# Flamingo layers for 32 sequences on one core: norms placed inside the cross attentions, weights loaded earlier, bias of the last feed-forward on VectorE

## The chip, the cores and the metric

One Trainium2 chip, one core. The metric is the device time of one execution in microseconds. The three runs of the kernel before took 2238.89, 2241.2 and 2230.48 us; their median is 2238.89 us.

## What is computed

Two layers of a gated transformer over x of 32 sequences, 56 tokens each, 128 channels. Each layer is a cross attention to 1500 context rows per sequence (16 heads of 8 channels, the first layer with a mask) and a feed-forward, each behind a layer norm and a tanh gate:

```python
x = x + tanh(g_xattn[0]) * L0_xattn(layernorm(x), ctx, ctx, mask, ...)
x = x + tanh(g_ffn[0])   * L0_ffn(layernorm(x), ...)
x = x + tanh(g_xattn[1]) * L1_xattn(layernorm(x), ctx, ctx, ...)
x = x + tanh(g_ffn[1])   * L1_ffn(layernorm(x), ...)

def L1_ffn(x, Wr, W1, b1, W2, b2):
    top_scores, top_idx = top_k(x.mean(axis=1) @ Wr, 2)       # 2 of 8 experts for each sequence
    weights = softmax(top_scores)
    h = einsum('btd,bkdf->bktf', x, W1[top_idx]) + b1[top_idx][:, :, None, :]   # f = 512
    h = gelu(h, approximate=False)
    y = einsum('bktf,bkfd->bktd', h, W2[top_idx]) + b2[top_idx][:, :, None, :]
    return einsum('bk,bktd->btd', weights, y)
```

L0_ffn is a causal self attention with rotary positions and a latent key and value, and a mixture of 8 experts with a shared one.

## The kernel before

Channels lie on the 128 partitions and the 1792 tokens along the free axis, in 4 chunks of 448 (`chunks_of`). `XT` holds x, `XN` the normalised x, `UPD` what the next gate adds, `HN` a second normalised copy. The program is a row of phases. Each is a block with its own semaphores and ends with their clearing and a barrier of all engines, so nothing of a phase runs beside the next one: load (L215), norm (L102), cross attention (L253), norm, self attention, RMS norm (L932), mixture of experts, norm, cross attention, norm, last feed-forward (L1187). Weights of a phase are loaded by SyncE in the norm ahead of it (`load_next`, L94).

**Norm.** Means come from a matmul with a constant matrix (L163), the deviations go to `dev` (VectorE, L202), ScalarE squares them (L175), small matmuls give the variances (L152), then square root (L177), reciprocal (L189) and a diagonal for each chunk (L192); a matmul spreads it over the partitions (L158) and VectorE multiplies (L206).

**Cross attention.** Scores need more than bf16, so queries and keys are split into three bf16 parts each. The opening does this for all queries and for the keys of the first sequence. Queries: matmul (L694), bias and scale into `UPD` (L910), first part by ScalarE (L810), remainder by VectorE (L915), second part (L816), third part (L922). SyncE stacks the parts with 12 DMAs (L415 for part 0, L427 for parts 1 and 2) into `qstack`. Keys: three matmuls of 500 columns (L518), first part by ScalarE (L739), remainder by VectorE (L868), second and third part by GpSimd (L471, L473). SyncE packs them into `kpack` with 6 DMAs for each half of the heads (L408), next to ones that it copies there (L418). GpSimd begins with memsets (L456 to L463); in the first layer it also turns the mask into penalties (`make_pen0` L487, `make_mask` L480), and VectorE finds live rows (L875, L876) once all stacks have landed. Matmuls with `qsel` place the stacked queries (L542), ScalarE unpacks them (L754), and the first row scores (L565) start. They need the first half of `kpack`. Then 32 batches follow in a loop written out by hand, in which keys, row maxima, exponentials and weighted sums of three neighbouring batches interleave. The queries' parts lie in the space of `kpack`'s second slot until they are stacked. Each engine runs its own list in order; a semaphore wait stops all that stands behind it on that engine.

**Last feed-forward.** Routing: pooled x (L1404), logits (L1305), the two best experts (L1409, L1410). For each sequence b, VectorE copies the two experts' `w1` (L1418), ScalarE their `w2` (L1387), each with the expert's number read from `where`. TensorE: `up` (L1323 with the weights, L1325 with the bias through the one-hot `chosen` and the three bf16 parts `b1p`, which GpSimd makes in L1288 to L1298), `turn` (transposes, L1333), `down` (L1343), `join` (L1350). ScalarE applies the Gelu between `up` and `turn` (L1395); VectorE takes the turned values (L1444), scales (L1457) and adds to x (L1464). TensorE's loop runs `up(b)`, `turn(b-1)`, `down(b-2)`, `join(b-3)`.

## Time and profile before

| | us |
|---|---|
| median of the runs | 2238.89 |
| the profiled execution | 2238.41 |
| its span in the profile | 2236.2 |
| load phase, first norm and first opening, to the first row scores | 57.29 |
| phase of the second norm ahead of a cross attention, and its opening, to the first row scores | 42.1 |
| last feed-forward, from 2113.4 | 122.8 |

| engine | busy us | share of the span |
|---|---|---|
| TensorE (matmul) | 2083.7 | 93% |
| VectorE | 1563.1 | 70% |
| ScalarE | 1327.1 | 59% |
| GpSimd | 834.0 | 37% |

Times are microseconds from the span's start. In the rows PE is TensorE's matmul, PEld its weight load, DVE VectorE, ACT ScalarE, POOL GpSimd, SPq and ACTq the instruction queues of SyncE and ScalarE; L12 is line 12 of the kernel. "idle before" is the time the engine waited ahead of the row, with what released it.

### The profile page before, as it was taken

Reading aid. Unit: us, or ns where it says so; the run is one execution under the profiler, and the core shown is the slowest. Engines: PE = TensorE matmul, PEld = TensorE weight load, DVE = VectorE, ACT = ScalarE, POOL = GpSimd, SP = SyncE. Lnnn points to the kernel's source line nnn. Section 1 sums busy time; section 2 is a strip of 40 time slices with the busy share of each in tenths; the row PEclk is TensorE's granted clock in tenths of the full one; section 3 lists DMA queues with packets and bytes.
Section 4 is the critical chain, followed back from the end, with each engine's and each line's share of the span. In section 5 each row is a group of like instructions: output and inputs, shape, how many; then the busy total and the mean of one; then the engine's idle time right before and its main releaser. Section 6 shows DMA issues by size and latency. Waiting matters only on the chain. (4 is left out here: it accounts for less than half of the span.)

```text
span 2236.2 us, 76552 instructions
## 1 busy us (share of the span) xinstructions
PE 2083.7 (93%) x30372; PEld 1493.8 (67%) x30374; DVE 1563.1 (70%) x4571; ACT 1327.1 (59%) x2326; POOL 834.0 (37%) x709
## 2 busy tenths in 40 slices
PE   4999999999999999979979689999999999999699
PEld 2677777777777777758865257766776776677455
DVE  3677777777777777747744577777777777777467
ACT  2566666666666666632333257767776777677354
POOL 5555555555555555305532223222222322221100
PEclk7999999999999999989988899999999999999799
DMA  5666555555655556310000364554455445544200
GB/s 150 160 151 150 148 147 144 145 146 148 148 145 147 148 147 145 82 35 1 0 19 0 91 147 112 139 139 113 114 141 136 112 119 142 120 122 99 77 8 12
DMA packets 88403, 248.76 MB, mean 111 GB/s; under 512 B 17680, under 2 KB 20152, under 8 KB 87888
## 3 DMA queue, kind: packets, MB, share of 16 engines
q1 hardware_dynamic: 79504, 198.66, 37.0%
q10 hardware_dynamic: 8640, 46.08, 7.0%
q8 instruction: 231, 3.78, 0.7%
q14 instruction: 28, 0.23, 0.0%
HBM read 90.48 MB, written 0.92 MB: 41 GB/s over the span
## 5 line engine op out<-in xcount | busy, mean ns | idle before, releaser
L843 DVE CUSTOM_DVE_ANT_0 p_scratch<-p_row_ps,p_maskb 128x500 f32<-128x500 f32 x768 | 503.3, 674 | 221.6 <-issue 214.3
L845 DVE TENSOR_REDUCE p_mxp<-p_row_ps 128x1 f32<-128x500 f32 x768 | 497.1, 674 | 168.6 <-PE p_row_ps L565 166.2
L588 PEld LDWEIGHTS p_sT_ps<-p_qpack,p_kpack 128*128 128x128 bf16 (+1 forms) x6144 | 439.9, 100 | 219.2 <-issue 62.5
L565 PE MATMUL p_row_ps<-p_kpack,p_qpack 128*128 128x500 bf16 x1536 | 527.2, 381 | 37.6 <-DVE p_mxp L845 14.1
L588 PE MATMUL p_sT_ps<-p_qpack,p_kpack 128*128 128x112 bf16 (+1 forms) x6144 | 547.5, 213 | 6.4 <-ACT p_qpack L761 1.6
L729 ACT ACTIVATE p_pT<-p_sT_ps 128x896 f32<-128x896 f32 x512 | 468.9, 916 | 59.6 <-PE p_sT_ps L588 51.7
L471 POOL TENSOR_TENSOR p_kpart<-p_krest,p_zero 128x500 bf16<-128x500 f32 x192 | 197.0, 1026 | 609.6 <-DVE p_krest L868 609.6
L604 PE MATMUL p_pv_ps<-p_pT,p_vx 128*32 128x112 f32 (+1 forms) x12288 | 405.9, 263 | 6.1 <-issue 5.0
L604 PEld LDWEIGHTS p_pv_ps<-p_pT,p_vx 128*32 128x32 f32 (+1 forms) x12288 | 286.1, 109 | 42.4 <-issue 6.2
L584 PE MATMUL p_sT_ps<-p_pen,identb 128*128 128x448 bf16 (+2 forms) x1024 | 284.3, 306 | 3.0 <-ACT p_qpack L761 1.2
L731 ACT ACTIVATE p_pT<-p_sT_ps 128x448 f32<-128x448 f32 x512 | 278.2, 543 | 0.0
L748 ACT ACTIVATE p_vx<-p_m_ps 128x512 f32<-128x512 f32 x192 | 114.7, 597 | 202.1 <-PE p_m_ps L524 202.1
L473 POOL TENSOR_TENSOR p_kpart<-p_krest,p_kpart 128x500 bf16<-128x500 f32 x192 | 219.2, 1142 | 15.0
L565 PEld LDWEIGHTS p_row_ps<-p_kpack,p_qpack 128*128 128x128 bf16 x1536 | 125.1, 99 | 145.0 <-issue 69.5
L739 ACT ACTIVATE p_kpart<-p_m_ps,x_bias 128x500 bf16<-128x500 f32 x192 | 130.0, 677 | 150.6 <-PE p_m_ps L518 150.6
L524 PEld LDWEIGHTS p_m_ps<-x_wv,x_ctxT 128*128 128x128 f32 (+1 forms) x1536 | 201.9, 191 | 15.5 <-issue 0.5
L518 PE MATMUL p_m_ps<-x_ctxT,x_wk 128*128 128x500 f32 x384 | 202.3, 609 | 8.6 <-DVE p_krest L868 8.5
L524 PE MATMUL p_m_ps<-x_wv,x_ctxT 128*128 128x128 f32 (+1 forms) x1536 | 203.4, 276 | 0.0
L480 POOL TENSOR_SCALAR p_maskb<-p_maskb 128x1500 f32<-128x1500 int32 x32 | 168.3, 5259 | 0.0
L868 DVE SCALAR_TENSOR_TENSOR p_krest<-p_m_ps,x_bias,p_kpart 128x500 f32<-128x500 f32 x192 | 140.5, 732 | 9.6 <-ACT p_kpart L739 9.6
L584 PEld LDWEIGHTS p_sT_ps<-p_pen,identb 128*128 128x128 bf16 (+1 forms) x1024 | 106.5, 104 | 35.0 <-issue 14.3
L881 DVE RECIPROCAL p_rrec<-p_m_ps 128x112 f32<-128x112 f32 x64 | 54.9, 858 | 62.3 <-PE p_m_ps L613 62.3
(245 smaller groups left out, 2362.5 us busy)
## 6 DMA issues: line engine op xcount, KB each, us to landing
p_kpack<-p_kpart SPq DMA_DIRECT2D x768, 187.5 KB, 6.4
x_ctxT<-in_ctxT ACTq DMA_DIRECT2D x60, 750.0 KB, 8.0
p_maskb<-in_mask SPq DMA_DIRECT2D x64, 328.1 KB
p_maskT<-in_maskT SPq DMA_DIRECT2D x32, 336.0 KB, 6.8
e_w<-in_w SPq DMA_DIRECT2D x2, 2048.0 KB
x_ctxT<-in_ctxT SPq DMA_DIRECT2D x2, 1500.0 KB
p_kpack<-p_ones SPq DMA_DIRECT2D x8, 375.0 KB
p_qstack<-p_kpack SPq DMA_DIRECT2D x24, 112.0 KB, 2.3
```

Source lines behind the costliest of these rows:

```text
L471: pool.tensor_tensor(kpart[:, s, 1, cols], krest[:, u, :], zero[:, 0:1].to_broadcast([C, SW]), ALU.add).then_inc(k1_ready, 1)
L473: pool.tensor_tensor(kpart[:, s, 2, cols], krest[:, u, :], kpart[:, s, 1, cols], ALU.subtract).then_inc(k2_ready, 1)
L518: pe.matmul(m0_ps[:, 0:SW], wk[:, :], ctxT[:, s, u * SW:(u + 1) * SW], start=True, stop=True).then_inc(k_done, 1)
L524: mm = pe.matmul(m1_ps[0:m, jj * C:(jj + 1) * C], ctxT[:, s, j * KC:j * KC + m], wv[:, :], start=True, stop=True)
L565: pe.matmul(row_ps[:, (SB * t + k) % 2, 0:SW], qpack[:, s, t, :, :].rearrange("x h q -> x (h q)"), kpack[:, s, t, k * SW:(k + 1) * SW], st ...
L584: pe.matmul(sT_ps[0:m, k, c0:c0 + len(group) * ROWS].rearrange("x (j h q) -> x j h q", h=2, q=T), res["identb"][:, 0:m], pen[:, s, j0:j0 + ...
L588: mm = pe.matmul(sT_ps[0:m, k, c:c + ROWS].rearrange("x (h q) -> x h q", q=T), kpack[:, s, t, j * KC:j * KC + m], qpack[:, s, t, :, 0:T], ...
L604: mm = pe.matmul(pv_ps[32 * g:32 * g + 32, (t % HALF) * ROWS:(t % HALF + 1) * ROWS], vx[0:m, s, j, t, :], pT[0:m, t % 2, j * ROWS:(j + 1) ...
L729: act.activation(pT[:, t % 2, 0:2 * TB * ROWS].rearrange("p (k w) -> p k w", k=2), sT_ps[:, 0:2, 0:TB * ROWS], ACT.Exp).then_inc(p_ready, 1)
L731: act.activation(pT[:, t % 2, 2 * TB * ROWS:], sT_ps[:, 2, 0:TB * ROWS], ACT.Exp).then_inc(p_ready, 1)
L843: dve.tensor_tensor_reduce(scratch[:, turn, :], bank, maskb[:, s, k * SW:(k + 1) * SW].bitcast(F32), 1.0, -3.0e38, ALU.add, ALU.max, mxp[: ...
L845: dve.tensor_reduce(mxp[:, t, k:k + 1], bank, AX.X, ALU.max).then_inc(s_taken, 1)
```

## The change

In the cross attentions the norm's steps move into the attention's own block, and the first keys' three matmuls stand between them; the deviations go to `HN`, the squares to `UPD`, the diagonal to `pT`. The weights of the first attention are loaded by ScalarE in the load phase, those of the second by SyncE in the RMS phase behind the experts' weights. The query casts of ScalarE come behind all three first key casts; ScalarE issues the stacks of parts 0 and 1 behind both rounds of casts, SyncE those of part 2 between the two halves of the packing. The mask is cleared first and loaded at once, and turned into penalties ahead of the key splits. In the last feed-forward the hidden values are copied without the Gelu, turned, and VectorE adds the bias, which is loaded with `w1`, while it takes them; the Gelu follows on ScalarE. GpSimd copies `w1` of the second expert. Buffers are tripled and the loop is one stage deeper.

```diff
@@ load_phase
         @block.scalar
         def _(act):
+            issue_loads(act, nxt)
             act.wait_ge(loaded, 16 * (len(todo) + 2))
@@ xattn_weights
-    [("wq", ...), ("wk", ...), ("wv", ...), ("wo", ...), ("bias", ...), ("ctxT", ...)]
+    [("wk", ...), ("bias", ...), ("wq", ...), ("wv", ...), ("wo", ...), ("ctxT", ...)]
@@ xattn_phase, sync
             if masked:
                 load_maskT(0)
-            for g in range(GROUPS):
-                sp.wait_ge(q0_ready, N)
-                sp.dma_start(qstack[0:PAIR_ROWS, g, :], qpart[g * PAIR_ROWS:(g + 1) * PAIR_ROWS, 0, :]).then_inc(qstack_dma, 16)
+                sp.wait_ge(maskb_zero, 1)
+                load_mask(0, 0)
+                load_mask(1, 1)
             sp.wait_ge(set_up, SETUPS)
...
-            for part, ready in ((1, q1_ready), (2, q2_ready)):
-                sp.wait_ge(ready, N)
-                for g in range(GROUPS):
-                    sp.dma_start(qstack[part * PAIR_ROWS:(part + 1) * PAIR_ROWS, g, :], qpart[g * PAIR_ROWS:(g + 1) * PAIR_ROWS, part, :]).then_inc(qstack_dma, 16)
             sp.wait_ge(k2_ready, SB)
             pack_keys(0, 0)
+            sp.wait_ge(q2_ready, N)
+            stack_queries(sp, 2)
             pack_keys(0, 1)
@@ xattn_phase, gpsimd
+            if masked:
+                pool.memset(maskb[:, :, :].bitcast(F32), 0.0).then_inc(maskb_zero, 1)
+            pool.memset(wide[:, :], 1.0).then_inc(wide_ready, 1)
             pool.memset(ones[:, :], 1.0).then_inc(set_up, 1)
...
             if masked:
                 make_pen0(0)
+                make_mask(0, 0, True)
             split_keys(0, 0)
             if masked:
-                make_mask(0, 0, True)
                 make_pen(0, 0, None)
@@ xattn_phase, tensor
+            for n in range(N):
+                if src_gate is not None:
+                    pe.wait_ge(x_ready, n + 1)
+                pe.matmul(wide_bank(n), res["avg"][:, :], XT[:, chunk(n)], start=True, stop=True).then_inc(mean_done, 1)
             pe.wait_ge(w_dma, W_ALL)
-            for n in range(N):
-                pe.matmul(query_bank(n), wq[:, :], XN[:, n * W:(n + 1) * W], start=True, stop=True).then_inc(q_done, 1)
-            for u in range(SB):
-                if u:
-                    pe.wait_ge(krest_ready, u)
-                keys(0, u)
+            keys(0, 0)
+            for n in range(N):
+                pe.wait_ge(sq_ready, n + 1)
+                for r in range(n * PER, (n + 1) * PER):
+                    mm = pe.matmul(var_ps[0:ROWS, r:r + 1], UPD[:, r * ROWS:(r + 1) * ROWS], res["avg"][:, 0:1], start=True, stop=True)
+            mm.then_inc(var_done, 1)
+            pe.wait_ge(krest_ready, 1)
+            keys(0, 1)
+            pe.wait_ge(wide_ready, 1)
+            for n in range(N):
+                pe.wait_ge(diag_ready, n + 1)
+                pe.matmul(wide_bank(n), wide[:, :], diag[:, n, :, :].rearrange("r t q -> r (t q)"), start=True, stop=True).then_inc(wide_done, 1)
+            pe.wait_ge(krest_ready, 2)
+            keys(0, 2)
+            for n in range(N):
+                pe.wait_ge(xn_ready, n + 1)
+                pe.matmul(wide_bank(n), wq[:, :], XN[:, chunk(n)], start=True, stop=True).then_inc(q_done, 1)
             pe.wait_ge(q2_ready, N)
@@ xattn_phase, scalar
+            for n in range(N):
+                act.wait_ge(dev_ready, n + 1)
+                act.activation(UPD[:, chunk(n)], HN[:, chunk(n)], ACT.Square).then_inc(sq_ready, 1)
             act.wait_ge(w_dma, W_ALL)
+            take_keys(0, 0, 0, None)
+            act.wait_ge(var_done, 1)
+            act.activation(sd[:, :], var_ps[0:ROWS, 0:NT], ACT.Sqrt, bias=res["eps"][0:ROWS, 0:1]).then_inc(sd_ready, 1)
+            take_keys(0, 0, 1, None)
+            take_keys(0, 0, 2, None)
...
+            act.wait_ge(q0_ready, N)
+            stack_queries(act, 0)
+            act.wait_ge(q1_ready, N)
+            stack_queries(act, 1)
             act.wait_ge(set_up, SETUPS)
             take_queries(0, 0)
@@ xattn_phase, vector
+            (gate into XT; deviations into HN)
             dve.wait_ge(w_dma, W_ALL)
+            rest_of_keys(0, 0, 0)
+            (reciprocal; four diagonals)
+            rest_of_keys(0, 0, 1)
+            for n in range(N):
+                dve.wait_ge(wide_done, n + 1)
+                dve.tensor_tensor(XN[:, chunk(n)], HN[:, chunk(n)], wide_bank(n), ALU.mult).then_inc(xn_ready, 1)
+            rest_of_keys(0, 0, 2)
@@ expert_ffn_phase, a helper, and gpsimd
+        def copy_w1(eng, b, k):
+            e = eng.value_load(where[b:b + 1, k:k + 1], min_val=0, max_val=E - 1)
+            eng.tensor_copy(w1c[:, b % 3, k, :], w1[:, bass.ds(e, 1), :].rearrange("c a f -> c (a f)")).then_inc(w1c_ready[k], 1)
...
+            pool.wait_ge(where_ready, 1)
+            for b in range(B):
+                if b >= 3:
+                    pool.wait_ge(turned_ready, b - 2)
+                if b:
+                    pool.wait_ge(w1c_ready[1], b)
+                copy_w1(pool, b, 1)
@@ expert_ffn_phase, up
-                pe.wait_ge(w1c_ready, 2 * b + 2)
                 for k in range(2):
-                    pe.matmul(h_ps[M * k:M * k + M, b % 2, :], x, w1c[:, b % 2, k, :], start=True, stop=False)
+                    pe.wait_ge(w1c_ready[k], b + 1)
                 for k in range(2):
-                    mm = pe.matmul(h_ps[M * k:M * k + M, b % 2, :], chosen[:, k, b:b + 1].to_broadcast([96, M]), b1p[:, :], start=False, stop=True)
+                    mm = pe.matmul(h_ps[M * k:M * k + M, b % 2, :], x, w1c[:, b % 3, k, 0:F1], start=True, stop=True)
...
-            for b in range(B + 3):
+            for b in range(B + 4):
@@ expert_ffn_phase, scalar
-            for b in range(B):
-                act.activation(hid[:, b % 2, :], h_ps[:, b % 2, :], ACT.Gelu).then_inc(hid_ready, 1)
-                copy_w2(b)
+            def take_hidden(b):
+                act.activation(hid[:, b % 2, :], h_ps[:, b % 2, :], ACT.Copy).then_inc(hid_ready, 1)
+            def activate(b):
+                act.wait_ge(turned_ready, b + 1)
+                act.activation(hidT[:, b % 3, :, :, :], hidT[:, b % 3, :, :, :], ACT.Gelu).then_inc(hidT_ready, 1)
+            for b in range(B + 2):
+                (take_hidden(b); activate(b - 2); copy_w2(b))
@@ expert_ffn_phase, vector
-                dve.tensor_copy(hidT[:, b % 2, :, :], t_ps[:, b % 2, :].rearrange("x (f c) -> x f c", c=C)).then_inc(hidT_ready, 1)
+                dve.tensor_tensor(hidT[:, b % 3, :, :, :], t_ps[:, b % 2, :].rearrange("x (f k m) -> x f k m", k=2, m=M), bias, ALU.add).then_inc(turned_ready, 1)
@@ build_program
+            later = xattn_weights(nc, ahead, layer(1), "x1_")
+            with ExitStack() as sooner:
+                now = moe_weights(nc, sooner, aps, "e0_")
+                rms_phase(nc, res, res["UPD"], res["HN"], res["rmsw"][:, 1:2], "p5_", now, later)
+                moe_phase(nc, res, now, "p6_")
+            xattn_phase(nc, res, layer(1), later, None, "p8_", gate(2))
```

## Rows read from the trace of the kernel before

**Rows 1.** Windows, second opening: busy by engine (instructions), TensorE's clock, DMA share, GB/s

```profile
1245.20:1287.30 42.10, 20.51 (x74) 10.37 (x76) 20.45 (x32) 10.94 (x19) 13.39 (x12) 0.73 0.50 130
```

**Rows 2.** Timeline, first opening: start, duration, engine, line, operation, out<-in, count, idle before

```profile
12.98 3.75 PE L152 MATMUL p_var<-avg,p_sq 128*112 128x1 f32 x32
...
18.13 5.30 PE L158 MATMUL p_mean<-p_diag,p_ones 112*128 112x448 f32 x8 [1.40 <-DVE p_diag L192]
...
24.84 1.35 POOL L456 MEMSET p_ones<- 128x1500 bf16 x1 [16.90 <-POOLq L80]
...
27.97 1.00 PE L518 MATMUL p_m_ps<-x_ctxT,x_wk 128*128 128x500 f32 x2
...
33.17 0.42 POOL L463 MEMSET p_vx<- 128x192 f32 x1
...
44.28 5.26 POOL L480 TENSOR_SCALAR p_maskb<-p_maskb 128x1500 f32<-128x1500 int32 x1
...
45.67 9.45 SPq L408 DMA_DIRECT2D p_kpack<-p_kpart  x12
...
52.16 0.22 DVE L875 TENSOR_SCALAR p_live<-p_m_ps 128x56 f32<-128x56 f32 x1 [8.99 <-DMA p_qstack<-p_kpack]
...
57.29 0.57 PE L565 MATMUL p_row_ps<-p_kpack,p_qpack 128*128 128x500 bf16 x1 [4.00 <-DMA p_kpack<-p_kpart]
```

**Rows 3.** Timeline, second opening, the same columns

```profile
1253.75 4.94 PE L158 MATMUL p_mean<-p_diag,p_ones 112*128 112x448 f32 x8 [1.40 <-DVE p_diag L192]
...
1260.14 2.49 PE L694 MATMUL p_sT_ps<-XN,x_wq 128*128 128x448 f32 x6 [1.45 <-PEq L80]
...
1263.42 0.68 DVE L910 TENSOR_SCALAR UPD<-p_row_ps,x_bias 128x448 f32<-128x448 f32 x1
...
1273.03 3.98 DVE L922 TENSOR_TENSOR p_kpack<-UPD,p_kpack 128x448 bf16<-128x448 f32 x4
...
1274.61 1.39 POOL L473 TENSOR_TENSOR p_kpart<-p_krest,p_kpart 128x500 bf16<-128x500 f32 x1
...
1279.49 9.60 SPq L408 DMA_DIRECT2D p_kpack<-p_kpart  x12
...
1281.26 0.53 PE L542 MATMUL p_m_ps<-p_qstack,qsel 96*128 96x56 bf16 x8 [2.30 <-DMA p_qstack<-p_kpack]
...
1287.30 0.57 PE L565 MATMUL p_row_ps<-p_kpack,p_qpack 128*128 128x500 bf16 x1 [5.51 <-DMA p_kpack<-p_kpart]
```

**Rows 4.** Groups by line, second opening: count, busy us, mean ns, idle before

```profile
L868 DVE SCALAR_TENSOR_TENSOR p_krest<-p_m_ps,x_bias,p_kpart 128x500 f32<-128x500 f32 x3 | 2.2, 737 | 4.7 <-ACT p_kpart L739 4.7
...
L739 ACT ACTIVATE p_kpart<-p_m_ps,x_bias 128x500 bf16<-128x500 f32 x3 | 2.0, 672 | 5.7 <-PE p_m_ps L518 5.7
```

**Rows 5.** Windows of 2 us: a load from HBM, and packing inside SBUF

```profile
12.00:14.00 2.00, 2.00 (x15) 1.39 (x13) 1.25 (x2) 1.12 (x3) 0.00 (x0) 1.00 0.95 390
...
1285.00:1287.00 2.00, 0.00 (x0) 0.00 (x0) 0.00 (x0) 0.00 (x0) 0.00 (x0) 0.50 1.00 251
```

**Rows 6.** The chain that ended last, one batch: start, share, engine, tile, line

```profile
2158.15 1.01 PE p_h_ps L1323 x4
2159.16 0.22 PE p_h_ps L1325 x2
...
2161.35 1.01 PE p_h_ps L1323 x4
```

**Rows 7.** Groups by line, last feed-forward, 2140 to 2220: busy, mean ns, idle before

```profile
L1387 ACT ACTIVATE p_w2c<-e_w 128x512 f32 x51 | 32.1, 630 | 36.3 <-PE p_y_ps L1343 35.3 <-issue 0.3
```

**Rows 8.** Timeline, start of the last feed-forward

```profile
2120.60 1.07 DVE L1418 COPY p_w1c<-e_w 128x512 f32 x1 [0.21 <-issue]
...
2121.91 1.98 PE L1323 MATMUL p_h_ps<-p_w1c,XN 128*64 128x512 f32 x4 [2.46 <-DVE p_chosen L1426]
...
2127.27 1.98 PE L1323 MATMUL p_h_ps<-p_w1c,XN 128*64 128x512 f32 x4 [2.41 <-DVE p_w1c L1418]
```

**Rows 9.** GpSimd's copies in the expert phase: ns min/median/max, first and last start

```profile
L1129 POOL COPY p_comb_wide<-p_comb x20: 393/610/1067, 1191.7 to 1203.2; 112x512 f32<-112x512 f32 x16, 112x256 f32<-112x256 f32 x4
```

211 lines of the change are left out of this document (96 added, 115 removed).

## The prediction

> **What bounds the kernel now.** I read the stages first (busy time and granted clock by windows), then the order of instructions in the two openings and in the last feed-forward, and for that feed-forward the chain that ended last. The two batch loops of the attentions keep TensorE nearly always busy and no line of their code changes, so they are left at their length. What the change touches lies between them: two openings in which the engines hand small pieces to each other. From the end of the mixture-of-experts phase to the first row scores of the second cross attention 42.1 us pass, with TensorE busy for 20.5 of them at a mean clock of 0.73 [rows 1]. The end of an opening is a DMA: the first row scores (L565) start at 57.29 and at 1287.30 us, both released by the packed keys (`kpack`) [rows 2, 3]. Behind that stands SyncE's order: the key parts are complete when GpSimd's last L473 ends, 1274.61 + 1.39 = 1276.0, but SyncE is still issuing query stacks and starts on `kpack` only at 1279.49 [rows 3]. The last feed-forward is different: there the chain is TensorE alone, one batch every 3.20 us (2158.15 to 2161.35), of which the bias matmuls (L1325) take 0.22 [rows 6].
>
> **The second opening (times of the old trace).** Edits: the norm's block and its teardown go, its work runs inside the attention's block; the first keys stand between its steps; the weights were loaded two phases before; GpSimd's memsets start with the phase, so they lie under the norm.
> Query side. One key matmul pair (1.00 us at full clock, L518 [rows 2]) now stands ahead of the variance matmuls, so variance and everything behind comes 1.0 to 1.1 later; a second pair fits into the wait for the diagonal, which in the old trace leaves TensorE idle for 1.4 us ahead of L158 [rows 3]. L158 then ends at 1253.75 + 4.94 + 1.1 = 1259.8. The third pair takes 1.0; the query matmuls start at 1260.8 instead of 1260.14, since the teardown that used to lie between is gone. Last scaled queries: 1263.42 + 0.68 = 1264.1 before, 1264.8 after. The query side alone gains nothing; it loses 0.7.
> Key side. The third keys leave TensorE at 1260.8, then one cast (0.67), one rest (0.74) [rows 4] and GpSimd's pair, of which the old trace shows 1.39 for one with VectorE busy beside it [rows 3]; I take 2.4 for both: complete at 1264.7 against 1276.0. SyncE is free, so packing starts 14.8 us earlier than at 1279.49.
> Query stacks. ScalarE now issues parts 0 and 1 behind its two rounds of casts, from about 1267.5; nothing else is queued on ScalarE then but the queries' unpacking, which needs them anyway. SyncE issues part 2 behind the first half of the packing; the third parts need DVE for up to 3.98 us (L922 [rows 3]) and are ready by then. Each issue keeps its engine for about 0.8 us (9.60 for 12 [rows 3]), so SyncE is through with six packs and four stacks by about 1272.7.
> What is late next is the transfers. Six packs of 192 KB (187.5 x 1024 bytes) and twelve stacks of 115 KB are 2.53 MB, all between 1264.7 and the landing. The nearest row is 251 GB/s for such SBUF-to-SBUF traffic while all DMA engines are busy [rows 5]; from the pack's first issue to its landing the same 1.15 MB took 1287.30 - 1279.49 = 7.8 us, which is 148 GB/s with latency in it. I take 220, nearer to the first since the start-up is paid once: 11.5 us, landing at about 1276.7. Placing the queries takes 0.53 (L542 [rows 3]), unpacking them two casts of at most 0.67 each [rows 4]: 1.8 us until row scores can start. First row scores at 1278.5 instead of 1287.30: gain 8.8. Bounds: 3.7 at 148 GB/s, 10.8 if only the issues count.
>
> **The first opening.** Same edits, and the load phase also issues the attention's weights, on ScalarE's queue. Loads from HBM ran at 390 GB/s [rows 5]; the added 1.8 MB would hold the load phase back by 4.6 us if all of it went ahead of the small tensors, and by nothing if it stayed behind. The small ones are first and the large context is last, so I take 0.5. After that: variance starts at 12.98 + 0.5 + 1.0 = 14.5 and takes 3.75 [rows 2]; the step to the end of L158 was 18.13 + 5.30 - 16.73 = 6.7, and the second keys stand in it at the lower clock, 0.4 more than the idle they fill: 25.3. Third keys and queries 1.0 + 3.3, scaling 0.7, remainder 2.2: the second casts are done and the stacks begin at about 32.6.
> GpSimd is the other chain. Its memsets ran from 24.84 to 33.17 + 0.42, 8.8 us [rows 2]; with one small one more they end at 17.2 under the norm; the first pen (an estimated 2.7, about half the mask, since it has under half its elements), the mask 0.2 + 5.26 (L480 [rows 2]), moved ahead of the splits, ends at 25.3. Three splits at 2.4 to 2.8 (twice 1.39) end at about 33.0. The mask loads are issued behind the mask's own memset near 11, into a time in which the DMA engines had nothing to do. So the packs start at 33.0 instead of 45.67 and compete with no mask. 2.53 MB at 220 GB/s from 32.6: landed at 44.1. In the old trace the live rows start at 52.16, released by the stacks' landing; with them (two steps, L875 with 0.22 the first [rows 2]) the 1.8 become an estimated 2.5: 46.6 instead of 57.29, gain 10.7 (bounds 5.1 at 148 GB/s, 12.5 by issues alone; the load phase can take up to 4 of either).
>
> **The moved loads of the second attention** are six issues at the end of SyncE's list in the RMS phase and 1.8 MB behind the experts' weights on the same queue. Nobody waits for them there; they cost nothing unless the RMS phase ended within 3 us of its last load, and the phase is longer than that.
>
> **The last feed-forward.** The bias goes to VectorE, as the second operand of the step that takes the turned hidden values; the Gelu moves behind it. Gone are the b1 loads, GpSimd's splits of them, the choosing matmuls and two bias matmuls a batch. (1) Start: the first `up` (L1323, 2121.91) waited for `b1p` and `chosen` [rows 8]; now it waits for the routing and one copy, about 1.8 us earlier. The second `up` (2127.27) waited for two copies of `w1` by VectorE; half of them are GpSimd's now, 2.8 earlier in all. (2) TensorE's period falls from 3.20 by 0.22 to 2.98: 31 x 0.22 = 6.8 [rows 6]. (3) End: one scaling instead of two, 0.35; the extra pipeline stage moves work from the front to the tail and opens gaps there, estimated -0.6. Sum 2.8 + 6.8 + 0.35 - 0.6 = 9.3. Cover: ScalarE has now four activations of 512 columns a batch, 4 x 0.63 = 2.5 [rows 7], below 2.98 while reading the expert numbers costs under 0.5. VectorE loses a copy and a scaling. GpSimd makes one copy of 512 columns a batch; its nearest row took 0.39 to 1.07 [rows 9]. Bounds for this part: 2.6 (period unchanged) to 11.5 (the clock rises earlier, since TensorE starts earlier and has no pause).
>
> **Sum.** 10.7 + 8.8 + 9.3 = 28.8. The profiled execution took 2238.41 us (span 2236.2), 0.5 below the median of the runs shown; 2238.41 - 28.8 = 2209.6. The half microsecond to the median is below what I can tell, so the forecast is 2210.
>
> **Rivals.** (a) The transfers set the openings at the low rate. For: 7.8 us for 1.15 MB, and ScalarE's stacks now run beside SyncE's packs. Against: 251 GB/s while all engines work. Gains 5.1 + 3.7 + 9.3 = 18.1: 2220.3. The Trainium skill, "DMA: Bandwidth & Descriptors", section "Issuing engines are not separate DMA queues", holds that DMAs from different engines run on the same 16 DMA engines and that spreading them only saves issue time. By that rule the second queue brings no bandwidth, and this rival is what it gives here; no row of before has two busy queues with such traffic.
> (b) ScalarE sets the feed-forward's period at 3.2: four activations with two register reads behind each release. For: 2.5 is close to 2.98. Against: in the old trace it idles 36.3 us between its copies, waiting for TensorE [rows 7]. Gain 10.7 + 8.8 + 2.6 = 22.1: 2216.3.
> (c) Slower than before: GpSimd sets the feed-forward's period. It reads the expert number and copies `w1`, and `up` waits for it. No row shows its register read. One copy is 0.39 to 1.07; a VectorE copy beside GpSimd took 1.07 as well (2120.60 [rows 8]), so they disturb each other. The change loses as a whole from the point where the period exceeds 3.2 + 22/31 = 3.9 us; at 4.5 us it costs 40, less 22: 2256. Against: the read would have to take over 2.8 us. The Trainium skill, "SBUF — State Buffer", section "Who interferes with whom", says that GpSimd and some VectorE instructions exclude each other at one port for a whole instruction. With that rule alone GpSimd waits one VectorE copy more, which would still fit into 2.98.
> (d) (a) and (b) together: the gain is 11.4 at most and, with a few us of load-phase delay, about 9: 2229.
>
> **Chances and range.** Forecast 0.60, (a) 0.21, (b) 0.09, (d) 0.06, (c) 0.04. A measurement of this kernel tells about 0.5% (11 us) from no change. The forecast, (a) and (b) are faster by more than that, 0.90; (d) within, 0.06; (c) slower, 0.04. The range goes from the best bounds (12.5 + 10.8 + 11.5 = 34.8, 2203.6) to rival (a) with a little beyond: 2203 to 2221.
>
> **What would show it.** Right: the first row scores of the second attention some 33 us after its phase begins (before: 42); GpSimd's last split 11 us earlier there; the stacks' landing, not the packs', releases them; L1323's successor every 2.98 us, no line for the bias on TensorE. Wrong: `kpack` or `qstack` landing over 14 us after the first pack; a period above 3.1 with ScalarE or GpSimd as releaser; a load phase beyond 9 us; a loop of an attention whose length changes by over 2 us, which I have left out altogether.

## The result, and the profile after

The changed kernel is faster: median 2217.86 us of seven runs (2214.35 to 2226.65) beside 2238.59, ratio 0.9926 (95%: 0.991 to 0.9942), a gain of 16.6 us (13.0 to 20.1). (The two medians alone lie 20.7 apart; what follows goes by the ratio and its interval.) In a second series the ratio was 0.9912 (0.9878 to 0.9946). On the scale of the prediction's profiled execution, 2238.4 x 0.9926 = 2221.8: the forecast of 2210 was 12 too low, and the range's end of 2221 just missed (the interval of the ratio reaches from 2218.3 to 2225.4). The profiled execution of the changed kernel took 2215.81 (span 2213.9).

The span cut at the same events, for the kernel before, the changed kernel, and the changed kernel in a second profiled execution (`e9_changed_again`). "Output" is ScalarE's `take_out`, which writes a batch's result.

| stretch | before | after | again | predicted |
|---|---|---|---|---|
| load and first opening, to the first row scores | 57.29 | 54.42 | 54.77 | -10.7 |
| first row scores to first output | 53.80 | 51.62 | 51.62 | 0 |
| to the last output of the first cross attention | 860.96 | 859.60 | 859.85 | 0 |
| second norm and self attention, to the mixture's norm | 191.82 | 194.65 | 194.13 | 0 |
| mixture's norm and mixture | 81.41 | 80.86 | 80.86 | 0 |
| second opening, to the first row scores | 42.02 | 39.31 | 39.18 | -8.8 |
| first row scores to first output | 48.70 | 47.04 | 46.91 | 0 |
| to the last output of the second cross attention | 757.57 | 754.67 | 761.60 | 0 |
| last norm | 20.63 | 20.36 | 20.46 | 0 |
| last feed-forward, from the pooling | 122.00 | 111.41 | 111.44 | -9.3 |
| sum | 2236.2 | 2213.9 | 2220.8 | -28.8 |

The two openings gave 2.7 and 2.8 where 19.5 were forecast. Two stretches that were left out altogether moved both times, the first batches (-2.2, -1.7) and the self attention (+2.3 to +2.8). The second loop's remainder moved by 7 us between two executions of one kernel.

First opening of the changed kernel, in the columns of [rows 2] (L735 stands where L152 was, L742 for L158, L445 for L408, L932 for L875, L599 for L565; L407 is a query stack):

```profile
12.11 4.82 PE L729 MATMUL p_sT_ps<-XT,avg 128*128 128x448 f32 x6 [12.11 <-PEq L80]
...
23.34 6.07 DVE L977 TENSOR_TENSOR p_pT<-ident,p_sd 112x448 f32<-112x448 f32 x4
...
23.98 5.64 POOL L514 TENSOR_SCALAR p_maskb<-p_maskb 128x1500 f32<-128x1500 int32 x1
...
28.93 1.02 PE L742 MATMUL p_sT_ps<-p_pT,p_wide 112*128 112x448 f32 x2 [1.36 <-DVE p_pT L977]
...
36.22 4.68 SPq L445 DMA_DIRECT2D p_kpack<-p_kpart  x6
38.32 9.10 ACTq L407 DMA_DIRECT2D p_qstack<-p_kpack  x8
40.94 4.29 SPq L407 DMA_DIRECT2D p_qstack<-p_kpack  x4
45.27 6.39 SPq L445 DMA_DIRECT2D p_kpack<-p_kpart  x6
...
52.00 0.21 DVE L932 TENSOR_SCALAR p_live<-p_m_ps 128x56 f32<-128x56 f32 x1 [11.57 <-DMA p_qstack<-p_kpack]
...
54.42 0.58 PE L599 MATMUL p_row_ps<-p_kpack,p_qpack 128*128 128x500 bf16 x1 [1.30 <-issue]
```

Three things are to be seen. The first matmul comes at 12.11 (7.78 before). VectorE's four diagonals take 6.07 us, about as long as GpSimd's mask lasts: the third of them alone takes 4.46, the others 0.61 to 0.63. And between the first pack and the landing lie 15.8 us, in which SyncE issues not only six packs and four stacks but also the six packs of the second half, from 45.27 on.

Second opening, its window and its order, against [rows 1, 3]:

```profile
1241.10:1280.46 39.36, 20.62 (x74) 10.84 (x75) 18.97 (x32) 11.30 (x19) 12.76 (x12) 0.74 0.52 115
```

```profile
1262.21 4.27 SPq L445 DMA_DIRECT2D p_kpack<-p_kpart  x6
...
1264.41 8.84 ACTq L407 DMA_DIRECT2D p_qstack<-p_kpack  x8
1266.55 4.52 SPq L407 DMA_DIRECT2D p_qstack<-p_kpack  x4
1271.11 6.19 SPq L445 DMA_DIRECT2D p_kpack<-p_kpart  x6
...
1278.62 0.53 PE L576 MATMUL p_m_ps<-p_qstack,qsel 96*128 96x56 bf16 x8 [10.31 <-DMA p_qstack<-p_kpack]
```

The packs start at 1262.21 in a phase that begins 4.1 earlier, so 13.1 us sooner than in [rows 3]; the landing of the stacks ends the wait, 16.4 us after the first pack.

Windows of the changed kernel while it waits for the stacks, and of both kernels from their first row scores (the kernel before in the second fence; the number behind the five busy times is TensorE's granted clock, 0.50 being 1.2 GHz and 1.00 2.4 GHz, then come the DMA engines' share and GB/s):

```profile
40.00:52.00 12.00, 2.05 (x15) 1.20 (x16) 0.43 (x2) 0.00 (x0) 0.00 (x0) 0.50 0.97 225
...
54.40:64.40 10.00, 9.02 (x32) 4.04 (x32) 7.55 (x29) 2.63 (x4) 6.71 (x6) 0.80 0.29 64
```

```profile
57.30:67.30 10.00, 9.59 (x22) 4.63 (x23) 5.85 (x23) 1.95 (x3) 4.09 (x4) 0.53 0.71 153
```

The DMA engines are full, at 225 GB/s. And in the first 10 us after the row scores TensorE ran 22 matmuls at 0.53 of its clock before, 32 at 0.80 after.

The last feed-forward, its start and one batch of the chain that ended last, against [rows 6, 8] (L1374 is `up`, L1382 the turning, L1392 `down`, L1332 the copy of `w1`):

```profile
2107.34 0.50 DVE L1332 COPY p_w1c<-e_w 128x516 f32 x1 [0.82 <-issue]
...
2107.89 1.97 PE L1374 MATMUL p_h_ps<-p_w1c,XN 128*64 128x512 f32 x4 [2.73 <-DVE p_w1c L1332]
```

```profile
2160.30 1.01 PE p_h_ps L1374 x4
2161.31 0.59 PE p_t_ps L1382 x4
2161.90 1.02 PE p_y_ps L1392 x16
2163.28 1.01 PE p_h_ps L1374 x4
```

One batch is 2163.28 - 2160.30 = 2.98, all of it TensorE's.

### The profile page after: what moved, and what is told of

It reads as the page before. It is cut to its first block and busy times, and to the rows that moved or that the text cites. A ratio compares the mean times of both kernels' runs of the same rounds, so it can differ in the third digit from the quotient of the medians.

```text
span 2213.9 us, 76368 instructions
## 1 busy us (share of the span) xinstructions
PE 2073.4 (94%) x30296; PEld 1488.4 (67%) x30298; DVE 1538.2 (69%) x4505; ACT 1344.9 (61%) x2358; POOL 846.5 (38%) x734
## 5 line engine op out<-in xcount | busy, mean ns | idle before, releaser
L599 PE MATMUL p_row_ps<-p_kpack,p_qpack 128*128 128x500 bf16 x1536 | 526.1, 380 | 24.7 <-DVE p_mxp L902 14.0
L599 PEld LDWEIGHTS p_row_ps<-p_kpack,p_qpack 128*128 128x128 bf16 x1536 | 124.9, 99 | 129.8 <-issue 54.8
L558 PEld LDWEIGHTS p_m_ps<-x_wv,x_ctxT 128*128 128x128 f32 (+1 forms) x1536 | 200.1, 189 | 14.8
L527 POOL TENSOR_TENSOR p_pen<-p_pen,p_live 128x672 bf16<-128x672 bf16 x32 | 47.0, 1470 | 136.3 <-PE p_sT_ps L622 118.3
```

What stands on the lines that cost most here:

```text
L558: mm = pe.matmul(m1_ps[0:m, jj * C:(jj + 1) * C], ctxT[:, s, j * KC:j * KC + m], wv[:, :], start=True, stop=True)
L599: pe.matmul(row_ps[:, (SB * t + k) % 2, 0:SW], qpack[:, s, t, :, :].rearrange("x h q -> x (h q)"), kpack[:, s, t, k * SW:(k + 1) * SW], st ...
```

## The experiments

Each is a kernel of its own; "changed" is the changed kernel, line numbers are its own. Totals are ratios to the kernel before on the same chip. A pack is a DMA of key parts into `kpack`, a stack one of query parts into `qstack`; landing is when the last stack has arrived. The places to compare are the first pack, the landing of the stacks (L932 in the first opening, L576 in the second) and the first row scores (L599).

### The second half's packs held back

```
             stack_queries(sp, 2)
-            pack_keys(0, 1)
             sp.wait_ge(qstack_dma, 16 * 3 * GROUPS)
+            pack_keys(0, 1)
```

> Changed kernel, but SyncE waits for all twelve query stacks to land before it packs the second half of the first keys (both cross attentions). In the changed kernel the stacks land 15.8 us (first opening) and 16.4 us (second) after the first pack is issued, and the second half's packs are issued in the last 6.7 us of that. Theory A, bytes on the shared DMA engines: without those six packs (1.1 MB) in the way the stacks land 2 to 3.5 us earlier in each opening (13 us after the first pack), row scores begin as much earlier, total 3 to 6 us less unless the late half then holds the fifth pair of the first batch. Theory B, issuing: the eight stacks that ScalarE issues take 1.1 us each whatever else moves, the last is issued 9.1 us after its first, and landing moves by under 0.7 us; total within 1.5 us of the changed kernel, or later by 1 to 3 where the second half is now late.

Ratio 0.989 (0.9859 to 0.9921). First opening:

```profile
21.65 2.38 DVE L977 TENSOR_TENSOR p_pT<-ident,p_sd 112x448 f32<-112x448 f32 x4
...
32.08 5.18 DVE L990 TENSOR_TENSOR UPD<-UPD,p_kpack 128x448 f32<-128x448 f32 x4
...
36.80 5.75 SPq L445 DMA_DIRECT2D p_kpack<-p_kpart  x6
37.30 8.99 ACTq L407 DMA_DIRECT2D p_qstack<-p_kpack  x8
42.59 4.50 SPq L407 DMA_DIRECT2D p_qstack<-p_kpack  x4
50.69 4.15 SPq L445 DMA_DIRECT2D p_kpack<-p_kpart  x6
50.69 0.22 DVE L932 TENSOR_SCALAR p_live<-p_m_ps 128x56 f32<-128x56 f32 x1 [11.29 <-DMA p_qstack<-p_kpack]
```

Landing 13.9 us after the first pack (15.8) and, in the second opening, 13.4 (16.4). Theory A had 2 to 3.5 less, B under 0.7: with 1.9 and 3.0 less A holds for these bytes. Holding them back costs the first batch nothing (first output 51.6 and 46.9 us after the first row scores, as in the changed kernel). The ScalarE issues still take 1.1 us each.

The same trace shows something else. Nothing ahead of the first pack was changed, yet the diagonals began 1.7 us earlier (21.65), were through before the mask and took 2.38 us. TensorE's clock had stayed at 1.00 until 22.5, to 20.9 in the changed kernel. In return the subtractions of the queries fell beside GpSimd's last splits and took 5.18 us (2.97 in the changed kernel), and the first pack came 0.6 later. The next two kernels did the same. So whether the mask meets the diagonals changes from one execution to the next.

### All stacks on SyncE

```
-            act.wait_ge(q0_ready, N)
-            stack_queries(act, 0)
-            act.wait_ge(q1_ready, N)
-            stack_queries(act, 1)
...
             pack_keys(0, 0)
+            sp.wait_ge(q0_ready, N)
+            stack_queries(sp, 0)
+            sp.wait_ge(q1_ready, N)
+            stack_queries(sp, 1)
             sp.wait_ge(q2_ready, N)
             stack_queries(sp, 2)
             pack_keys(0, 1)
```

> Changed kernel, but SyncE issues all twelve stacks, between the two halves of the packs (both cross attentions); ScalarE issues none. Theory A, bytes: the same 2.5 MB stand ahead, now with the second half's packs strictly behind them, so the stacks land 13 us after the first pack instead of 15.8 and 16.4, 3 us earlier. Theory B, issuing: six packs at 0.78 us and twelve stacks at 0.7 to 1.1 us in one row are 13.1 to 17.9 us of issuing and 2 us of landing behind it: stacks land 15 to 20 us after the first pack, 0 to 4 us later than in the changed kernel. Total for A 6 us less than the changed kernel, for B 0 to 8 us more.

Ratio 0.9913 (0.9885 to 0.994). Landing 14.3 and 14.6 us after the first pack: between the two, 1.5 to 1.8 earlier than with two queues. SyncE issues twelve stacks in 8.43 us, 0.70 each, where ScalarE needs 1.14 in the changed kernel. An issue therefore has no fixed price: it is longer where the other queue has packs in flight. But this kernel also has the second half's packs behind the stacks, as the first experiment has, and beside that one, which keeps both queues, it lands 0.4 and 1.2 us later (14.3 and 14.6 against 13.9 and 13.4). So most of what it gains is the order; the second queue as such saves those 0.4 to 1.2. By the Trainium skill, "DMA: Bandwidth & Descriptors", section "Issuing engines are not separate DMA queues", it can only save issue time, and the trace agrees: in the changed kernel, with 0.97 of the DMA engines' time used at 225 GB/s, it brought no bandwidth.

### Stacks of few columns

```
+            cols = slice(2 * T, tokens) if rest else slice(0, 2 * T)
...
             pack_keys(0, 1)
+            for part in range(3):
+                stack_queries(sp, part, True)
+            sp.wait_ge(qrest_dma, 16 * 3 * GROUPS)
```

> Changed kernel, but the twelve stacks carry only the 112 columns (of 1792) that the first two batches read; the other 1680 columns follow in twelve more DMAs on SyncE behind the second half's packs, and are waited for only before the third batch (both cross attentions). The issues ahead of the first row scores are as many as before, their bytes fall from 1.34 MB to 0.08 MB. Theory A, bytes: the stacks land about 2 us after their last issue, and the issues themselves get shorter than 1.1 us because nothing backs up: landing 9 to 11 us after the first pack instead of 15.8 and 16.4, both openings 5 to 7 us shorter, total 10 to 13 us under the changed kernel. Theory B, issuing: eight issues of 1.1 us remain on ScalarE, from 2.1 us after the first pack: landing 13 us after it, 3 us earlier in each opening, total 5 to 6 us less.

Ratio 0.9893 (0.986 to 0.9925). Landing 9.4 and 11.8 us after the first pack, first row scores at 48.36 (54.42) and 35.2 us after the phase's start (39.3): theory A in the first opening; the 11.8 of the second lies between A's 11 and B's 13. A's total of 10 to 13 us less did not come: by the ratios it is 4 to 7. The first output comes 55.0 us after the first row scores instead of 51.6, so of 6.1 us won in the first opening 2.6 are left there.

### The mask behind the penalties

```
                 make_pen0(0)
-                make_mask(0, 0, True)
             split_keys(0, 0)
             if masked:
                 make_pen(0, 0, None)
+                make_mask(0, 0, True)
```

> Changed kernel, but GpSimd makes the first mask after it has split the first keys, as the kernel before does, not ahead of it. Only the first opening is touched. Theory C, contention: VectorE's four diagonals took 6.07 us there beside GpSimd's mask (5.64 us), 2.69 in the second opening and 2.23 in the kernel before; without the mask beside them they take 2.3 to 2.8 us, the norm's wide matmuls, the queries and the stacks come 3 to 3.5 us earlier, GpSimd's splits 3 to 5 us earlier, and the total is 3 us less. Rival: the diagonals are slow for a reason of their own (a buffer just written, the clock): they stay near 6 us, and only the splits move; total within 1 us. A second rival: the mask itself then comes last, since it starts behind the splits and the first penalties: row scores' reader on VectorE waits for it, total 0 to 3 us more.

Ratio 0.992 (0.9893 to 0.9948). First pack at 34.42 (36.22), landing at 50.19 (52.00). The diagonals took 3.99 us, beside GpSimd's first split instead of the mask: shorter, not undisturbed. The text above says that the kernel before has this order too; it does not, since there the mask stands between the splits and the penalties, while this edit puts it behind both. `make_pen` waits for the stacks, so the mask behind it starts only at 52.06, and the second rival is what happened:

```profile
52.06 5.26 POOL L514 TENSOR_SCALAR p_maskb<-p_maskb 128x1500 f32<-128x1500 int32 x1
...
57.45 0.06 DVE L899 MEMSET p_carrier<- 128x1 f32 x1 [6.75 <-POOL p_maskb L514]
```

The first output came 2.2 us later than in the changed kernel (108.23 and 106.04), and theory C's 3 us less did not show.

### First loads behind the small ones

```
             sp.dma_start(res["gather"][:, :, :, :], ins["gather"]).then_inc(loaded, 16)
+            issue_loads(sp, nxt)
...
-            issue_loads(act, nxt)
             act.wait_ge(loaded, 16 * (len(todo) + 2))
```

> Changed kernel, but in the load phase the first cross attention's loads are issued by SyncE behind the seven small ones and not by ScalarE beside them. Theory D, the shared load: in the changed kernel the last small load landed at 10.96 us, at 6.64 in the kernel before, because 1.76 MB more were in flight beside it; queued behind them they cost the small ones nothing, the load phase ends at 6.6 to 7.3 us, the first mean matmul comes at 7.8 to 8.5 us (12.11 in the changed kernel), and the first opening ends 3.5 to 4.3 us earlier; total 3.5 to 4.3 us less. Rival: TensorE's order has the first keys ahead of the variances, and the context lands only at 13 to 15 us when it starts behind the small loads, so that of 4 us won at the means 2 or more are lost again at the first keys matmul (17.86 us in the changed kernel): total 0 to 2 us less. Nothing else moves by more than 1 us.

Ratio 0.9896 (0.9872 to 0.9921). The load phase, this kernel first:

```profile
6.73 0.20 ACT L252 ACTIVATE gates<-gates 128x4 f32<-128x4 f32 x1 [4.68 <-DMA gather<-in_gather]
...
7.88 4.82 PE L729 MATMUL p_sT_ps<-XT,avg 128*128 128x448 f32 x6 [7.88 <-PEq L80]
...
13.94 1.00 PE L552 MATMUL p_m_ps<-x_ctxT,x_wk 128*128 128x500 f32 x2
```

```profile
10.96 0.21 ACT L252 ACTIVATE gates<-gates 128x4 f32<-128x4 f32 x1 [6.06 <-DMA gather<-in_gather]
```

4.2 us of loading come back, and the first keys follow at 13.94 (17.86): the rival's loss at the context did not occur beyond 0.5. The diagonals still took 6.08 beside the mask, and L742's second pair ran at half the clock (1.86 us, 1.02 in the changed kernel); ScalarE's stacks came 2.0 earlier (36.32), row scores at 51.70, 2.7 earlier. Theory D, smaller at the end than at its start.

### The last feed-forward alone

Kernel before, with `expert_ffn_weights`, `expert_ffn_phase` and the layout of `w1` of the changed one.

> Kernel before with the last feed-forward of the changed kernel alone (its bias added by VectorE, the third buffers, the copies split between VectorE and GpSimd). Theory E, the parts are independent: the last feed-forward takes 111.4 us from its first pooling to the end instead of 122.0, its batches 2.98 us instead of 3.20, everything ahead of it as in the kernel before: norm, self attention and its surroundings 191.5 us from the last output of the first cross attention to the mixture's norm; total 10.6 us less, 2228. Rival F, the 2.8 us that the changed kernel loses in the unchanged self attention (194.3 us, 193.7 to 195.8 in four variants of it) is scatter of the clock from run to run: then this kernel, whose instructions up to there are those of the kernel before, shows 193 to 195 us too, and the 191.5 of the one trace of the kernel before was a lucky draw; the total is then scattered by as much.

Ratio 0.9951 (0.9935 to 0.9967), 11.0 us. From the pooling to the end 111.5 us; the self attention's stretch 191.6 by the table's count (the expectations count from the end of the last output, 0.3 later). Theory E: the parts are independent, and the old value came a second time. Windows of the norm ahead of the self attention (this kernel, then the changed one twice) show what differs:

```profile
972.82:1000.97 28.15, 21.75 (x88) 13.51 (x89) 15.05 (x26) 6.46 (x12) 0.24 (x2) 0.72 0.24 68
```

```profile
965.95:996.38 30.43, 23.61 (x89) 14.62 (x89) 15.14 (x27) 6.46 (x12) 0.25 (x2) 0.66 0.22 62
```

```profile
966.55:996.71 30.16, 23.35 (x88) 14.74 (x89) 15.13 (x26) 6.46 (x12) 0.24 (x2) 0.66 0.22 63
```

The same 88 or 89 matmuls, VectorE and ScalarE busy for as long, but a granted clock of 0.66 and not 0.72, and 2 us more.

### Three repairs together

The edits of the first and the fifth experiment, and:

```
                 make_pen0(0)
-                make_mask(0, 0, True)
             split_keys(0, 0)
             if masked:
+                make_mask(0, 0, True)
                 make_pen(0, 0, None)
```

> Changed kernel with three repairs: the second half of the first keys' packs held back until the query stacks have landed (both cross attentions); the cross attention's first loads behind the small ones; GpSimd's first mask between the split of the first keys and the first penalties, not ahead of the split. Theory A+C+D, the repairs add: holding back 1.3 us in the first opening and 2.6 in the second, the loads 3.5 to 4, the mask 1.7 to 3.5 (no operation of VectorE beside the 5.3 us mask, and the splits earlier): row scores of the first cross attention at 45 to 47 us (54.42), those of the second 36.8 us after its phase begins (39.3), total 8 to 11 us less than the changed kernel, 2207 to 2210. Rival: what the first opening wins is partly given back in the first batch, because TensorE's clock stands at half for some 20 us from where the stacks are waited for: then row scores come at 46 but the first batch's output follows 53 to 55 us after them instead of 51.6, total 5 to 7 us less.

Ratio 0.988 (0.9859 to 0.99), median 2209.97. Row scores at 44.71, first output 53.1 us later, second opening 36.8. The openings are theory A's, the first batch is the rival's, and the total, 7 to 10 us under the changed kernel by the ratios, is nearer theory A's 8 to 11. The mask met VectorE's subtractions this time; the stacks, begun 1.9 us after the last pack was issued, took 0.69 each to issue:

```profile
28.06 6.06 DVE L990 TENSOR_TENSOR UPD<-UPD,p_kpack 128x448 f32<-128x448 f32 x4
...
28.69 5.64 POOL L514 TENSOR_SCALAR p_maskb<-p_maskb 128x1500 f32<-128x1500 int32 x1
...
34.16 5.50 ACTq L407 DMA_DIRECT2D p_qstack<-p_kpack  x8
```

### The stacks spread otherwise

```
+            sp.wait_ge(q0_ready, N)
+            stack_queries(sp, 0)
             sp.wait_ge(k2_ready, SB)
             pack_keys(0, 0)
-            sp.wait_ge(q2_ready, N)
-            stack_queries(sp, 2)
...
-            act.wait_ge(q0_ready, N)
-            stack_queries(act, 0)
             act.wait_ge(q1_ready, N)
             stack_queries(act, 1)
+            act.wait_ge(q2_ready, N)
+            stack_queries(act, 2)
```

> As the kernel with the three repairs, and the stacks spread otherwise: SyncE stacks the first part of the queries as soon as it is cast, ahead of the first half of the packs, and ScalarE stacks parts two and three; eight stacks still are ScalarE's, but no stack of SyncE's waits behind the packs. Theory B, issuing: the eight ScalarE issues of 0.9 to 1.1 us set the landing, which comes 9 to 10.5 us after the last cast of part two, in both openings: no different from the kernel with three repairs within 1 us, or up to 1 us later where the packs now stand behind four stacks. Theory A, bytes: the bytes ahead of the landing are the same 2.5 MB, started 1 to 2 us earlier because SyncE's queue is not idle: landing 1 to 2 us earlier in each opening, total 2 to 4 us less.

Ratio 0.9906 (0.9886 to 0.9925). The same landing (42.24 and 42.29), row scores at 44.66, the second opening 37.7 instead of 36.8. Not better, as theory B had it.

### The changed kernel once more

> The changed kernel once more, beside the two below. Theory G, the unchanged phases moved with the change and not by chance: from the last output of the first cross attention to the mixture's norm 193.7 to 195.8 us, as in the eight traces of kernels with the changed cross attention so far (191.5 and 191.6 in the two traces with the old one), landing of the stacks 15.3 to 16.5 us after the first pack in both openings. Rival, scatter: 191 to 193 us in that stretch in this trace. For the second loop, where no such line divides the kernels (802.0 to 808.4 us), both expect 802 to 809.

Ratio 0.9912 (0.9878 to 0.9946). The self attention's stretch took 194.1, the landing came 16.1 and 16.3 us after the first pack, the diagonals took 6.07: theory G. The second cross attention from first row scores to last output took 808.5 us, 801.7 in the first trace, with the same code: that is scatter.

### The mask behind the queries

The three repairs, and in front of `make_mask(0, 0, True)`:

```
+                pool.wait_ge(q2_ready, N)
```

> The kernel with the three repairs, its first mask moved once more: GpSimd starts it when VectorE has made the last part of the queries. In the kernel with three repairs VectorE's three subtractions of two SBUF operands took 5.53 us beside the 5.64 us mask, where they take 0.55 each alone, as the diagonals did in the changed kernel. Theory C, contention of the mask with VectorE's two-operand work: with nothing of VectorE's beside it the mask costs nothing, the four subtractions take 2.2 to 2.3 us, stacks are issued 3.2 us earlier (first at 31 us, not 34.2) and row scores of the first cross attention come at 41.5 to 43.5 us (44.7). Rival A, bytes: the first half's packs were nearly through when the stacks started in the kernel with three repairs; started 3 us earlier they meet, the landing stays 13.5 to 14.2 us after the first pack, and row scores come at 44 to 45 us, under 1 us better. Total 0 to 3 us under the three repairs.

Ratio 0.9856 (0.9829 to 0.9883), median 2209.67, beside 2221.46 for the changed kernel in the same series: 11.8 us under the changed kernel. It is not to be told from the three repairs (0.988), measured in another series.

```profile
28.59 2.21 DVE L991 TENSOR_TENSOR UPD<-UPD,p_kpack 128x448 f32<-128x448 f32 x4
28.64 4.19 SPq L445 DMA_DIRECT2D p_kpack<-p_kpart  x6
30.85 8.10 ACTq L407 DMA_DIRECT2D p_qstack<-p_kpack  x8
...
33.18 5.26 POOL L514 TENSOR_SCALAR p_maskb<-p_maskb 128x1500 f32<-128x1500 int32 x1
41.80 3.20 SPq L445 DMA_DIRECT2D p_kpack<-p_kpart  x5
41.80 0.22 DVE L933 TENSOR_SCALAR p_live<-p_m_ps 128x56 f32<-128x56 f32 x1 [8.85 <-DMA p_qstack<-p_kpack]
```

The subtractions take 2.21 and the stacks start 3.3 us earlier, yet the landing moves by 0.5 only, 13.2 us after the first pack. Both are to be seen: the contention is real, and what it delayed did not set the landing. ScalarE's issues, now beside the packs, take 1.01 each and not 0.69. Rival A.

### TensorE kept busy

In the kernel of the experiment above:

```
-            for bank in (sT_ps[:, 0, :], sT_ps[:, 1, :], sT_ps[:, 2, :], m1_ps[:, :]):
+            for bank in (sT_ps[:, 0, :], sT_ps[:, 1, :], sT_ps[:, 2, :], m1_ps[:, :]) * 8:
```

> As the kernel with the mask behind the queries, and TensorE runs its four matmuls that set the banks eight times over, 32 of 512 columns in place of 4 (7 to 13 us of work in a wait of 8 to 10 us, in both openings). Theory H, the clock: TensorE's granted clock is 0.50 through the wait and for 4 to 12 us after the first row scores, and this is why an opening that ends earlier is followed by a first batch that takes longer (51.6 us to the first output from row scores at 53 to 54 us, 53.1 from 44.7). With TensorE at work in the wait the clock is back before the row scores or soon behind them, and the first output follows 49 to 51 us after them in the first attention, 46 to 47.5 in the second (49.4): total 3 to 6 us less. Rival: the clock stays low or returns at the same place, and the matmuls only put off the row scores where they are not through when the stacks land: total 0 to 3 us more.

Ratio 0.9853 (0.9824 to 0.9883), not to be told from the kernel without it. Windows of the wait and of the 10 us after the first row scores, without the extra matmuls and with them:

```profile
31.00:44.00 13.00, 3.00 (x24) 1.61 (x24) 2.46 (x6) 1.37 (x3) 7.24 (x5) 0.52 0.80 191
44.20:54.20 10.00, 9.41 (x23) 4.20 (x23) 6.17 (x25) 2.49 (x4) 6.11 (x5) 0.60 0.80 168
```

```profile
31.00:44.00 13.00, 9.46 (x52) 4.19 (x52) 2.34 (x6) 1.16 (x3) 6.97 (x4) 0.87 0.75 186
44.30:54.30 10.00, 8.38 (x42) 4.17 (x43) 8.79 (x35) 3.23 (x5) 8.06 (x7) 1.00 0.80 168
```

The clock is up, 42 matmuls pass where 23 did, and the first output follows the first row scores after 51.3 us (53.1) and 45.7 (47.9): theory H holds as a mechanism, for 2 us in each attention. The landings came later (13.5 and 13.9 us after the first pack, not 13.2 and 13.4), and of the total nothing is proved; the forecast 3 to 6 us less did not come.

### Few bytes, nothing beside them

The kernel with the mask behind the queries, with the stacks of few columns and the second half still held back.

> The kernel with the mask behind the queries, and its twelve stacks carry only the 112 columns of the first two batches (0.08 MB in place of 1.34); the rest follows in twelve DMAs behind the second half's packs and is waited for before the third batch. Ahead of the landing stand 1.15 MB of packs and nothing else. Theory A, bytes: the kernel with the mask behind the queries had 2.47 MB land in 13.2 and 13.3 us (187 GB/s); 1.2 MB would take 6.5 us at that rate, so issuing sets the landing: ScalarE's eight issues end 2.2 us + 8 x 0.7 = 7.8 us after the first pack, landing 9 to 9.5 us after it, 4 us earlier than there in both openings. Theory B, issuing alone: the issues stay at 1.0 to 1.1 us each, landing 12 to 13 us after the first pack, as there. What is late next, by both: the keys of the second batch, whose packs need the buffer in which the rest of the queries waits; the first output follows the first row scores by 54 to 56 us in the first cross attention (53.1 there), and by 48 to 50 in the second (47.9), so that of 8 us won in the two landings 3 to 6 are kept: total 3 to 6 us less.

(By the sizes of the issues the packs and stacks are 2.53 MB, not the 2.47 of this text.) Ratio 0.9883 (0.986 to 0.9905). Landing 10.4 and 10.5 us after the first pack, between A's 9 to 9.5 and B's 12 to 13:

```profile
30.18 4.20 SPq L447 DMA_DIRECT2D p_kpack<-p_kpart  x6
32.39 6.99 ACTq L409 DMA_DIRECT2D p_qstack<-p_kpack  x8
34.52 3.28 SPq L409 DMA_DIRECT2D p_qstack<-p_kpack  x4
...
40.59 0.22 DVE L941 TENSOR_SCALAR p_live<-p_m_ps 128x56 f32<-128x56 f32 x1 [6.10 <-DMA p_qstack<-p_kpack]
```

Eight issues of 7 KB take 0.87 us each. The first outputs came 56.0 and 54.3 us after the first row scores (53.1 and 47.9), so what was won at the landing, 2.8 us from the first pack, went again and more, and the total is no better (0.9883). In the second opening the trace shows the reason that was expected: the second batch's packs need the buffer in which the rest of the queries lies, they start 14.9 us after the first row scores (11.8 in the kernel with the mask behind the queries), and TensorE waits 3.2 us for them at 1295.28, a wait that the other does not have. In the first they start 13.7 us after (13.3), with a wait of 2.4; what makes the rest of the loss there is open.

## Why the prediction failed, and where it held

**The key side held in the second opening.** The first pack was due 14.8 us sooner; it came 13.1 sooner. (In the first opening it was due at 33.0 and came at 36.22, for the reasons given below.) The 1.6 missing are the norm's means, which met a clock of 0.73 in a stretch where the old trace has 1.00 (windows of 6.4 us from the phase's start). The 1.8 us from landing to row scores were 1.84, the 2.5 of the first opening 2.42. The stacks' landing, not the packs', ended both openings, as listed under "right".

**The transfers failed: bytes left out, and issuing taken as hidden.** The step reads "2.53 MB ... I take 220: 11.5 us". The rate alone was not wrong: 225 GB/s while the stacks are waited for. But the step left out the second half's packs, another 1.15 MB that SyncE's queue issues before the stacks have landed. The wait from first pack to landing was 15.8 and 16.4 us where 11.5 and 12.0 were counted (from 1264.7 to 1276.7 is 12.0; half a microsecond has no term), 4.3 and 4.4 too much. The experiments take it apart: 10.4 us are left when the stacks carry almost nothing; the stacks' bytes add 2.8 (13.2); the second half's packs add 2.6 to 3.0 (15.8 and 16.4). So 2.6 to 3.0 of the excess are those packs; the other 1.4 to 1.7 stay when they are held back, and 2.53 MB in 13.2 us are 192 GB/s. The 10.4 are ScalarE's issues: they begin 2.2 us after the first pack, eight at 0.87 are 7.0, and 1.2 lie from the last to the landing (in the third experiment, with as few bytes, 1.0, 7.1 and 1.2); with more bytes in flight one costs 1.01 to 1.14, where 0.8 was counted and hidden behind the transfer. Rival (a) named this sign (a landing more than 14 us after the first pack) and its time of 2220.3 is close to what came; its reason, the 148 GB/s of one queue's packs, is not what the trace shows, so that it came out near is luck.

**The load phase failed.** "The small ones are first ... I take 0.5": they are first in SyncE's queue, but ScalarE's loads are in another and run beside them, so the small ones landed at 10.96 and not 6.64. The bound of 4.6 was nearly the value, 4.3, and the sign "a load phase beyond 9 us" came. The fifth experiment gives 4.2 back at the first matmul, of which 2.7 are left at the row scores. The rest of the first opening follows: the first transfer was due at 32.6 and came at 36.22, 3.6 late; with the 4.3 of the transfers that is the 7.9 us by which the landing, due at 44.1, came at 52.00.

**What was not in the sum at all.** Nobody priced the mask beside VectorE's diagonals (6.07 us against 2.23). ScalarE's stacks, due at 32.6, came 5.7 us late at 38.32. If the load phase is charged with its 3.8, 1.9 remain for the mask, but the runs do not add up like that: the loads alone brought the stacks 2.0 earlier, the mask behind the penalties 1.7, and both together, in the tenth experiment, 7.5. In the first experiment the diagonals missed the mask by chance, and the stacks came 1.0 earlier and the first pack no sooner. The mask's place ahead of the splits was counted, and was the wrong place: with the mask behind them and the half held back, the first pack came at 28.11 instead of 33.58 and the landing at 42.29 instead of 49.29 (the three repairs against the loads alone). Beside the subtractions the same contention was worth 0.5 us at the landing, as the tenth experiment shows.

The first batches run 2.2 and 1.7 us shorter: TensorE's clock is back at 1.00 4.0 and 3.3 us after the first row scores, where it took 9.4 and 8.2 before. What decides this is not shown. It is not the length of the wait alone: with the three repairs VectorE waits 6.0 us for the stacks and not 11.6, and the clock is back only 8.0 us after the first row scores. The self attention's stretch is 2.3 to 2.8 us longer. In twelve traces with the changed cross attention it took 192.6 to 198.0 us, nine of them 194.0 to 194.7; in the two with the old one 191.6 and 191.8. The windows put some 2 us of it on the clock in the norm; why the low stretches fall worse when the same code starts 6 to 15 us earlier is left open. The last loop's remainder (754.7 to 761.6 us over fourteen traces of the same code) is scatter, and the sum below leaves it out.

**The last feed-forward held.** Period 2.98 as forecast, ScalarE and GpSimd inside it, so rivals (b) and (c) fell. The total was 10.6 against 9.3: the first `up` came 2.4 us earlier after the pooling, and `up` to `up` over the first five batches took 16.6 us against 20.2, of which 1.1 are the period, so the start was worth 4.8 (2.8 in the sum). The tail cost 1.0 more than before (0.25 in the sum): in the profile's chain it runs through ScalarE's last copies of `w2` (2205.29 to 2206.58), behind which the last Gelus queue.

**The moved loads** cost nothing, as forecast: from the mixture's norm to its end 80.86 against 81.41.

Together: openings 14.0 short, self attention 2.6 short, feed-forward 1.3 over, first batches (3.9), the first loop (1.2) and the two other phases (0.8) 5.9 over: 28.8 - 9.4 = 19.4 by the traces, inside the interval of the ratio. That the total came within 12 us of the forecast is in part luck: the 5.9 were in no term of the sum, and the openings alone would have left it 14 short.

## What to carry to other kernels

When a wait for a transfer becomes the last thing, add up everything that any queue issues before it lands, not only what it needs, and add up the issues too; what is needed later goes behind it (2.6 to 3.0 us here). Loads that share the DMA engines with small ones that a phase waits for belong in the same queue behind them (4.2 us of loading here). And a step won ahead of a transfer may be worth little while the transfer sets the end: stacks begun 3.3 us earlier landed 0.5 earlier (the tenth experiment).
